# A cross-attention and FFN kernel: K and low-q operands placed by small DMA transfers, another load order, filler transposes and new step orders

### Which function is being tuned?

```python
x = x + xattn(layernorm(x), ctx, ctx, Wq, bq, Wk, bk, Wv, bv, Wo, bo)   # 32 query heads, 8 K/V heads, head size 32
x = x + ffn(layernorm(x), kernel, scale)

# xattn
Q = query @ Wq + bq ; K = key @ Wk + bk ; V = value @ Wv + bv
w = softmax(einsum('bhgqd,bhkd->bhgqk', Q, K) / sqrt(32))
y = einsum('bhgqk,bhkd->bhgqd', w, V) @ Wo + bo

# ffn
out = scale * (concat([x[..., :819], -4 * x[..., 819:]]) @ kernel)
```

### What was edited?

- SyncE issues the first K/V chunk ahead of x, and ScalarE issues the second and third chunk (`load_kvx`).
- TensorE runs 16 warm-up transposes instead of 24, and 28 more behind the first K/V chunk.
- K: ScalarE and VectorE write one tile of 128 rows each, high and low, for each j (`k_split`); SyncE then spreads it into `kpk` by 12 transfers for each j, each of 32 rows x 2 x 128 numbers (`spread_k`). `k_copy` is gone.
- q of the second half (j = 1): VectorE writes the low part of all 128 rows at once (`q_low`); SyncE moves it in two transfers of 64 rows for each g (`move_q`). `q_low` shares memory with `k_split[1]`.
- The step lists of all five engines are in new orders (only SyncE's is shown whole).

```diff
-N_WARM = 24
+N_WARM = 16
+N_FILL = 28
...
 SP_STEPS = (
-    ("load_x", 0), ("load_raw", 0), ("load_raw", 1), ("load_raw", 2), ("load_raw", 3), ("load_raw", 4),
-    ("load_raw", 5), ("load_x", 1), ("load_raw", 6), ("load_raw", 7), ("load_raw", 9), ("load_cols",),
-    ("load_raw", 8), ("load_raw", 10), ("load_raw", 11), ("load_raw", 12), ("load_raw", 13), ("load_raw", 14),
-    ("load_raw", 15), ("load_raw", 16), ("load_raw", 17), ("load_raw", 18), ("load_bo",), ("load_raw", 19),
-    ("load_raw", 20), ("load_raw", 21), ("load_raw", 22), ("load_raw", 23), ("load_raw", 24), ("load_x2", 0),
-    ("load_x2", 1), ("store", 0, 0), ("store", 0, 1), ("store", 1, 0), ("store", 1, 1), ("store", 1, 2),)
+    ("load_raw", 0), ("load_raw", 1), ("load_x", 0), ("load_raw", 4), ("load_raw", 5), ("load_x", 1),
+    ("load_raw", 6), ("load_raw", 7), ("load_raw", 9), ("load_raw", 8), ("load_cols",), ("load_raw", 10),
+    ("load_raw", 11), ("load_raw", 12), ("load_raw", 13), ("load_raw", 14), ("load_raw", 15), ("spread_k", 0),
+    ("load_raw", 16), ("load_raw", 17), ("load_raw", 18), ("spread_k", 1), ("load_raw", 19), ("load_raw", 20),
+    ("load_raw", 21), ("load_raw", 22), ("move_q", 0), ("move_q", 1), ("load_raw", 23), ("move_q", 2),
+    ("move_q", 3), ("load_raw", 24), ("load_bo",), ("load_x2", 0), ("load_x2", 1), ("store", 0, 0),
+    ("store", 0, 1), ("store", 1, 0), ("store", 1, 1), ("store", 1, 2),)
...
 ACT_STEPS = (
-    ("split_hi", 0), ("split_hi", 1), ("split_hi", 2), ("split_hi", 3), ("split_hi", 4), ("split_hi", 5),
-    ("split_hi", 6), ("split_hi", 7), ("xt_out", 0), ("split_hi", 9), ("split_hi", 8), ("xt_out", 1),
-    ("split_hi", 10), ("k_out", 0), ("split_hi", 12), ("split_hi", 11), ("k_out", 1), ("split_hi", 13),
...
+    ("load_kvx", 2), ("load_kvx", 3), ("split_hi", 1), ("split_hi", 0), ("split_hi", 2), ("split_hi", 3),
+    ("split_hi", 4), ("split_hi", 5), ("xt_out", 0), ("split_hi", 6), ("split_hi", 7), ("split_hi", 9),
+    ("split_hi", 8), ("xt_out", 1), ("split_hi", 10), ("k_out", 0), ("split_hi", 11), ("split_hi", 12),
+    ("k_out", 1), ("split_hi", 13), ("split_hi", 14), ("q_out", 0, 0), ("split_hi", 15), ("q_out", 0, 1),
...
+    q_low = [const(f"q_low{i}", [P, TOK], F32R) for i in range(2)]
+    k_split = [at(f"k_split{j}", [P, 2, TOK], F32R, r) for j, r in enumerate((R_PT, cursor[0] - 2 * KB))]
...
-    kv_done, k_hi, k_ready, v_ready = sem("kv_done"), sem("k_hi"), sem("k_ready"), sem("v_ready")
+    kv_done, k_hi, v_ready = sem("kv_done"), sem("k_hi"), sem("v_ready")
     k_low = sem("k_low")
+    k_spread = [sem(f"k_spread{j}") for j in range(J)]
+    q_moved = [sem(f"q_moved{g}") for g in range(G)]
...
+    N_SPREAD = 3 * U4
...
+            def spread_k(j):
+                sp.wait_ge(k_zeroed, j + 1)
+                sp.wait_ge(k_hi, j + 1)
+                sp.wait_ge(k_low, j + 1)
+                for u in range(U4):
+                    own = slice(u * HD, (u + 1) * HD)
+                    low = slice((u + 2) % U4 * HD, ((u + 2) % U4 + 1) * HD)
+                    for rows, part in ((own, HI), (low, HI), (own, LO)):
+                        sp.dma_start(kpk[j][rows, :, u // 2, part, u % 2, :].bitcast(F32),
+                                     k_split[j][own, part, :].rearrange("p (b k) -> p b k", b=NB).bitcast(F32)
+                                     ).then_inc(k_spread[j], 16)
+            def move_q(g):
+                sp.wait_ge(q_ready, q_count(1, g))
+                for tile in range(2):
+                    own, other = half(tile)
+                    sp.dma_start(qy[other, 1, g, tile, :].bitcast(F32),
+                                 q_low[g % 2][own, :].bitcast(F32)).then_inc(q_moved[g], 16)
...
+            def load_kvx(i):
+                _, k, c0, c1 = RAW_CHUNKS[i]
+                act.dma_start(kvx_raw[k][:, c0:c1], kvx[k, :, c0:c1]).then_inc(kvx_loaded[kvx_count(i)], 16)
...
             def k_out(j):
                 act.wait_ge(kv_done, j + 1)
-                act.wait_ge(k_zeroed, j + 1)
                 act.wait_ge(const_loaded, 16)
-                for u in range(U4):
-                    rows = slice(u * HD, (u + 1) * HD)
-                    act.activation(k_block(u, j, HI), k_bank[j][rows, 0:TOK].rearrange("p (b k) -> p b k", b=NB),
-                                   ACT.Identity, bias=cols_s[rows, C_BK + j:C_BK + j + 1]).then_inc(k_hi, 1)
+                act.activation(k_split[j][:, HI, :], k_bank[j][:, 0:TOK], ACT.Identity,
+                               bias=cols_s[:, C_BK + j:C_BK + j + 1]).then_inc(k_hi, 1)
...
             def k_out(j):
                 dve.wait_ge(const_loaded, 16)
-                for u in range(U4):
-                    rows = slice(u * HD, (u + 1) * HD)
-                    dve.wait_ge(k_hi, U4 * j + u + 1)
-                    dve.scalar_tensor_tensor(
-                        out=k_block(u, j, LO), in0=k_bank[j][rows, 0:TOK].rearrange("p (b k) -> p b k", b=NB),
-                        scalar=cols_s[rows, C_BK + j:C_BK + j + 1], in1=k_block(u, j, HI).bitcast(F32),
-                        op0=ALU.add, op1=ALU.subtract).then_inc(k_low, 1)
-            def k_copy(j):
-                dve.wait_ge(k_hi, U4 * (j + 1))
-                for tile in range(2):
-                    own, other = half(tile)
-                    last = dve.tensor_copy(
-                        kpk[j][other, :, tile, HI, :, :].rearrange("p b s k -> p b (s k)"),
-                        kpk[j][own, :, tile, HI, :, :].rearrange("p b s k -> p b (s k)"))
-                last.then_inc(k_ready, 1)
+                dve.wait_ge(k_hi, j + 1)
+                dve.scalar_tensor_tensor(
+                    out=k_split[j][:, LO, :], in0=k_bank[j][:, 0:TOK], scalar=cols_s[:, C_BK + j:C_BK + j + 1],
+                    in1=k_split[j][:, HI, :].bitcast(F32), op0=ALU.add, op1=ALU.subtract).then_inc(k_low, 1)
...
             def q_out(j, g):
                 dve.wait_ge(q_hi, q_count(j, g))
                 m = j * G + g
+                if j == 1:
+                    if g < 2:
+                        dve.wait_ge(k_spread[1], 16 * N_SPREAD)
+                    else:
+                        dve.wait_ge(q_moved[g - 2], 2 * 16)
+                    dve.scalar_tensor_tensor(
+                        out=q_low[g % 2][:, :], in0=q_bank[j][g][:, 0:TOK], scalar=bq_d[:, m:m + 1],
+                        in1=qy[:, j, g, 0, :].bitcast(F32), op0=ALU.add, op1=ALU.subtract).then_inc(q_ready, 1)
+                    return
                 for tile in range(2):
...
+            def warm(n):
+                for _ in range(n):
+                    pe.transpose(x_t[1][:, 0:P], ident[:, :], ident[:, :])
...
             def kv_chunk(k):
...
+                if k == 0:
+                    warm(N_FILL)
...
             def scores(n):
                 b, j, g = UNITS[n]
-                pe.wait_ge(q_ready, q_count(j, g))
+                if j == 0:
+                    pe.wait_ge(q_ready, q_count(j, g))
+                elif b == 0:
+                    pe.wait_ge(q_moved[g], 2 * 16)
                 if (b, g) == (0, 0):
-                    pe.wait_ge(k_low, U4 * (j + 1))
-                    pe.wait_ge(k_ready, j + 1)
+                    pe.wait_ge(k_spread[j], 16 * N_SPREAD)
                 if n == 1:
-                    pe.wait_ge(k_low, U4 * J)
+                    pe.wait_ge(k_low, J)
...
-            for _ in range(N_WARM):
-                pe.transpose(x_t[1][:, 0:P], ident[:, :], ident[:, :])
+            warm(N_WARM)
```

More of the change, by code:

```diff
@@ L82 @@
-POOL_STEPS = (
[L83 to L91, removed]
@@ L94 @@
-ACT_STEPS = (
-    ("split_hi", 0), ("split_hi", 1), ("split_hi", 2), ("split_hi", 3), ("split_hi", 4), ("split_hi", 5),
-    ("split_hi", 6), ("split_hi", 7), ("xt_out", 0), ("split_hi", 9), ("split_hi", 8), ("xt_out", 1),
-    ("split_hi", 10), ("k_out", 0), ("split_hi", 12), ("split_hi", 11), ("k_out", 1), ("split_hi", 13),
[L98 to L104, removed]
@@ L107 @@
-DVE_STEPS = (
[L108 to L125, removed]
@@ new lines @@
+    ("move_q", 3), ("load_raw", 24), ("load_bo",), ("load_x2", 0), ("load_x2", 1), ("store", 0, 0),
+    ("store", 0, 1), ("store", 1, 0), ("store", 1, 1), ("store", 1, 2),)
+POOL_STEPS = (
+    ("split_lo", 2, 0, 1), ("inv_std", 0), ("split_lo", 5, 0, 1), ("inv_std", 1), ("split_lo", 9, 0, 1),
+    ("split_lo", 8, 1, 2), ("split_lo", 10, 1, 2), ("scale_consts",), ("split_lo", 11, 0, 2),
+    ("split_lo", 13, 1, 2), ("split_lo", 15, 1, 2), ("split_lo", 15, 0, 2), ("split_lo", 16, 0, 2),
+    ("normalise", 0), ("normalise", 1), ("split_lo", 17, 1, 2), ("normalise", 2), ("normalise", 3),
+    ("normalise", 4), ("split_lo", 20, 1, 2), ("normalise", 5), ("split_lo", 19, 1, 2), ("split_lo", 18, 0, 2),
+    ("normalise", 6), ("normalise", 7), ("normalise", 8), ("normalise", 9), ("split_lo", 20, 0, 2),
+    ("split_lo", 19, 0, 2), ("normalise", 10), ("normalise", 11), ("normalise", 12), ("split_lo", 22, 1, 2),
```

(73 more changed lines are left out.)

### What did one profiled run look like?

The page is one execution under the profiler, slowest core; times in us unless marked ns, Lnnn a source line. Parts: engine busy times, 40 slices in busy tenths (PEclk is TensorE's granted clock), DMA queues, the critical chain, the costliest instruction groups (busy, mean ns, idle before and its releaser), DMA issues.

```text
span 115.5 us, 1930 instructions; the slowest of 8 cores (113.4 to 115.5 us)
## 1 busy us (share of the span) xinstructions
PE 104.7 (91%) x680; PEld 85.6 (74%) x680; DVE 75.0 (65%) x134; ACT 63.0 (55%) x185; POOL 63.0 (55%) x62
## 2 busy tenths in 40 slices
PE   4936899999999789789899899999999999999991
PEld 4925899998999679688868786858885786555460
DVE  0073657959569999599878985999304737766031
ACT  4024739359997935996999599997211003003000
POOL 7722299740439920657897889949999020030000
PEclk9997559999999999999999999999999999999999
DMA  2899999995838099800008999900000000020222
GB/s 54 200 301 287 325 320 298 321 346 166 307 79 321 9 285 255 341 27 0 6 0 308 196 252 373 329 4 0 3 0 0 6 0 0 0 91 0 91 91 91
DMA packets 6233, 17.56 MB, mean 152 GB/s; under 512 B 592, under 2 KB 1104, under 8 KB 6224
## 3 DMA queue, kind: packets, MB, share of 16 engines
q1 hardware_dynamic: 5184, 15.34, 43.1%
q0 software_dynamic: 1040, 2.10, 6.1%
HBM read 15.34 MB, written 1.05 MB: 142 GB/s over the span
## 4 chain that ended last, share of the span: by engine, by line
PE 51%; DVE 18%; ACT 14%; DMA 7%; issue 7%; SPq 1%; DVEq 0%
PE bank L851 19%; PE bank L883 11%; DMA kvx_raw<-kvx 7%; DVE qy L632 7%; ACT pr L516 6%; PE bank L744 5%; PE bank L755 4%; PE bank L821 4%; DVE kpk L605 3%; ACT kpk L499 3%; ACT wq_s L485 3%; PE bank L833 3%; PE bank L806 2%; DVE nb L640 2%; PE bank L769 2%
## 5 line engine op out<-in xcount | busy, mean ns | idle before, releaser
L784 PE MATMUL bank<-xt,wq_s 128*128 128x256 f32 x192 | 26.1, 287 | 1.5 <-DVE qy L632 1.3
L784 PEld LDWEIGHTS bank<-xt,wq_s 128*128 128x128 f32 x192 | 24.0, 191 | 3.1 <-DVE qy L632 1.8
L516 ACT ACTIVATE pr<-bank,nb 128x128 f32<-128x128 f32 x64 | 22.9, 413 | 5.6 <-DVE nb L640 5.6
L440 POOL TENSOR_TENSOR pr<-pr,rsum 128x512 f32<-128x512 f32 x16 | 18.1, 1139 | 9.2 <-DVE rsum L647 9.2
L851 PE MATMUL bank<-wo_a,qy 128*128 128x512 f32 x60 | 16.3, 403 | 0.3 <-issue 0.3
L516 ACT ACTIVATION_READ_ACCUMULATOR pr<-bank,nb 128x1 f32 x64 | 16.2, 253 | 0.0
L428 POOL TENSOR_TENSOR wq_s<-raw,wq_s 128x512 fp32r<-128x512 f32 (+1 forms) x6 | 10.4, 1749 | 8.3 <-ACT wq_s L485 8.3
L883 PE MATMUL bank<-ffn_s,xnt 128*128 128x512 f16 (+2 forms) x80 | 14.4, 337 | 0.0
L851 PEld LDWEIGHTS bank<-wo_a,qy 128*128 128x128 f32 x60 | 10.6, 188 | 2.6 <-issue 0.5
L485 ACT ACTIVATE kvx_s<-kvx_raw 128x768 fp32r<-128x768 f32 (+2 forms) x9 | 7.0, 774 | 10.1 <-DMA kvx_raw<-kvx 9.9
L883 PEld LDWEIGHTS bank<-ffn_s,xnt 128*128 128x128 f16 x80 | 7.1, 98 | 6.8 <-issue 0.5
(11 more groups left out here) (59 smaller groups left out, 173.2 us busy)
## 6 DMA issues: line engine op xcount, KB each, us to landing
raw<-wq SPq DMA_DIRECT2D x8, 512.0 KB, 14.8
raw<-wo SPq DMA_DIRECT2D x8, 512.0 KB, 6.9
kvx_raw<-kvx SPq DMA_DIRECT2D x7, 384.0 KB, 10.2
ffn_s<-ffn_w POOLq DMA_DIRECT2D x1, 2048.0 KB, 13.1
x_raw<-x SPq DMA_DIRECT2D x2, 512.0 KB, 8.1
x<-x SPq DMA_DIRECT2D x2, 512.0 KB, 7.2
out<-x SPq DMA_DIRECT2D x3, 256.0 KB, 2.0
bo_s<-bo SPq DMA_DIRECT2D x1, 512.0 KB, 5.0
```

Source lines behind the costliest of these rows:

```text
L440: pool.tensor_tensor(pr[n % PR][:, :, :], pr[n % PR][:, :, :], rsum[n % 2][:, :].unsqueeze(2).broadcast_to([P, U4, P]), ALU.mult).then_inc ...
L516: last = act.activation(pr[n % PR][:, u, :], score[n % AHEAD][:, u * P:(u + 1) * P], ACT.Exp, bias=nb[n % AHEAD][:, u:u + 1], accum_out=su ...
L784: last = pe.matmul(q_bank[j][g][:, 0:TOK], wq_s[j][:, k // 2, w_part, k % 2, g * P:(g + 1) * P], xt[:, k, x_part, :], start=k == 0 and (w_ ...
```

### How long did it take before?

| | |
|---|---|
| time, median of 3 runs | 116.8 us (116.68 to 117.17) |
| profiled execution: its own time | 117.27 us |
| profiled execution: span of the slowest core (core 1) | 115.5 us |
| spans of the eight cores 0 to 7 | 113.8, 115.5, 113.4, 114.6, 114.2, 115.1, 115.0, 114.1 us |
| granted TensorE clock of the eight cores | 0.985, 0.970, 1.000, 0.970, 0.985, 0.970, 0.970, 0.985 |
| busy TensorE / VectorE / ScalarE / GpSimd | 104.7 / 75.0 / 63.0 / 63.0 us |

### What was expected?

TensorE was taken as almost without idle time from about 16 us on, leaving the slow start and some middle idle time to gain. 116.8 - 2.0 - 0.7 - 1.3 + 0.5 = 113.3 us, range 110.9 to 116.0 us.

### Faster or slower?

The kernel now needs 4.7% more time.

| | |
|---|---|
| time, median | 122.57 us (121.88 to 122.94) against 116.98 us before (116.68 to 117.17) |
| ratio | 1.047, 95% interval 1.040 to 1.053 |
| profiled execution: its own time | 122.94 us |
| its span, slowest core (core 4) | 121.1 us |
| spans of the eight cores | 118.6, 120.9, 117.2, 119.2, 121.1, 117.8, 118.5, 116.5 us |

The change made the kernel 4.7% slower. The ratios leave out the executions in which the cores of one die lag together at a lower clock (one of the four here), the medians hold them, and the kernel before took 116.98, 116.75 and 116.48 us beside the three sets of runs, so what a part is worth is taken from the ratios. The lines of the page of core 4 that answer to those of before: the 40 slices (of 3.0 us each) and the chain.

What follows compares the result with a forecast made beforehand.

Steps and rivals of the forecast that it cites:

- A start that stays at the high clock is worth about 2 us.: Start of the kernel, TensorE's clock: staying at the high clock instead of about half speed saves 2.0 us.
- The fillers take time, mostly time that is idle now.: Start, TensorE: the filler transposes mostly fall into time now idle; no separate term in the sum.
- The first chunk can begin some 1.5 us earlier: Start, K/V loaded ahead of x: first chunk some 1.5 us earlier, 0.7 us counted, as all data must still arrive.
- The middle was to give 1.3 us: Middle, chain over VectorE and ScalarE: 6.5 us less VectorE work, but only 1.3 us counted, as TensorE waits little for it.
- I charge 0.5 us: SyncE's queue: spreading one j blocks it for 6.3 us and holds back weight loads; charged as 0.5 us lost.
- the strongest way to the other side: Held-back weight loads leave one 6.3 us blockade bare on TensorE, against 4.0 us gained: 119.1 us; chance of slower 0.11.

### Why was the prediction wrong?

The prediction was 113.3 us, 3% faster. Measured were 122.57 us against 116.98 us before, a ratio of 1.047 (1.040 to 1.053).

**The main cause, as the largest single part: 24 small K transfers in SyncE's in-order list.** With the moved low q they took 4.0 us of VectorE's and 3.5 us of ScalarE's work away, and put 17 us of issuing into the queue that also loads the weights. With the K part alone undone (ScalarE and VectorE write the K blocks again, all else new) the kernel took 118.35 us, a ratio of 1.017 in place of 1.047, which is about 3.4 us. The loss came along two paths, which the traces show:

- The last Q-weight load stood behind the first twelve. SyncE issued it at 41.48 us; in the kernel before its issue ended at 28.55 us, and with the one load moved ahead it was issued at 31.68 us. It landed at 47.48 us, and TensorE had been out of work since 47.57 us and got it back, split, at 50.46 us, at half clock. With that one load moved ahead the ratio was 1.035 (1.025 to 1.044), a gain that is barely clear of the noise.
- What was left then was the landing of the transfers themselves: TensorE waited for them at the first scores (0.2 to 1.7 us by core) and, through the low q of the second half of the Q projection (j = 1), for the second twelve (1.3 to 1.6 us). On the slowest core, once the fillers were gone as well, these waits were 2.5 us and 1.9 us. With the load moved and no fillers, undoing the K transfers took the ratio from 1.016 to 1.0055.

**The fillers are the second cause, and part of a start that is longer as a whole.** Without the 28 filler transposes the kernel took 119.88 us, a ratio of 1.028. With both the K part and the fillers undone it took 116.95 us, a ratio of 1.0055. So the K part is worth 2.3 to 2.9 points and the fillers 1.2 to 1.9 points, by which of them is undone first, and half a per cent is left.

**What this half per cent hides.** In the medians of the eight cores the Q projection started at 29.2 us after the change and at 25.2 us before it, 4.0 us later, and what follows took 89.3 against 89.0 us. With K part and fillers undone it still started 2.3 us later (27.5 us), but what follows took only 87.1 us, 1.9 us less than before the change. So a start that begins late costs about 2 us beside the fillers, and something that was left in, the moved low q or the new step orders, gives almost as much back. These figures are from one profiled execution of each kernel.

Point by point:

- *"A start that stays at the high clock is worth about 2 us."* This step failed, and it was the largest term. It took a difference between cores (113.4 us at a clock of 1.000, 115.5 us at 0.970) for something that the fillers would bring. The granted clock was low in the start after the change too, 0.50 at 10 to 15 us against 0.51 before. TensorE had been idle for 5.4 us ahead of the first K/V matmul, where no filler stood: 16 warm-up transposes ended at 5.3 us, and the fillers came behind the first chunk. The slowest core had a mean clock of 0.944, below the 0.970 of before. With 24 warm-up transposes, x first, no fillers and the weight load moved, the first six K/V matmuls did take 0.98 us or less on every core, in place of 1.65 us on seven of eight with 16 of them; but the mean clock of the slowest core was 0.971 in place of 0.993, and the time was the same.
- *"The fillers take time, mostly time that is idle now."* This step failed: they stood ahead of work that was ready. The second chunk had been split by 12.61 us, the fillers began at 13.37 us and took 4.29 us. Without them, the weight load moved in both, the first Q matmul came 1.1 us earlier (medians of the eight cores, 27.4 and 28.5 us), and the ratio fell from 1.035 to 1.016. Some of what they took was idle time after all, as TensorE then waited 0.82 and 0.87 us elsewhere in the start (slowest core).
- *"The first chunk can begin some 1.5 us earlier"*, with K/V ahead of x. It began later on every core: median 10.0 us against 7.5 us. Moving the first chunk ahead of x in the queue was not enough, since ScalarE now split its second part (128 KB) first, and that part landed at 8.9 us. The first part (256 KB) had landed 6.0 us after its issue at 0.73 us, so it lay unsplit for about 2.2 us, which is an estimate of what the order of the two splits cost on that core. The next two chunks, 768 KB from ScalarE's queue, were under way at the same time. The Trainium skill, "DMA: Bandwidth & Descriptors", section "Issuing engines are not separate DMA queues", says that transfers issued by different engines end up on the same 16 DMA engines and that issuing them from several saves issue time only. The trace agrees as far as it goes: with two issuing engines the 128 KB part took 7.7 us from issue to landing, with one 6.9 us (slowest core of each kernel). How much the second issuing engine did was not tested by itself.
- *The middle was to give 1.3 us*, from 6.5 us less VectorE work. The placing of K and low q did shrink by 6.5 us (13.2 to 6.7 us), VectorE's busy time by 4.0 us, as its low splits of K/V and Q weights took longer (11.2 to 15.0 us, groups that overlap in part). But TensorE's waits for the low q, 2.2 us in all, gave way to waits for transfers: in the slowest core 2.9 us for the weight chunk and 1.4 us for K. The kernel with the K work back on VectorE, 75.3 us busy, was about 3.4 us faster than the one with 71.0 us.
- *"I charge 0.5 us"* for the blockade of SyncE. This is the step that failed by most in what the runs show. The mechanism was named, and even written down as the strongest way to the other side, with 119.1 us; its size was taken as small without asking which load stands behind the transfers and when its data is needed. An issue took 0.70 us on average, gaps included, not 0.52 us, and the batch could not begin before K was ready at 33.0 us. Undone, the K part gave back about 3.4 us. That warning's time, 119.1 us, fell short as well: it set 4.0 us of gains against the blockade, of which the traces show at most the 1.9 us behind the start of the Q projection.

**Why undoing the start as well brought nothing in the time.** With the load moved, no fillers and the start of the kernel before (x first, all loads by SyncE, 24 warm-up transposes) the kernel took 118.36 us, against 118.47 us with the new start. The median span of the cores was 1.6 us shorter (113.7 against 115.3 us), the slowest core's only 0.5 us (116.2 against 116.7 us): that core waited 3.7 us for its second and third chunk and, in the middle, 4.4 us for K transfers and for the low q behind them. The metric takes the slowest core, and the better start did not reach it. Why that core differed was not tested.

**What stays open.** The last half per cent (ratio 1.0055 with K part and fillers undone) is what the later start costs less what the moved low q and the new step orders give. These were not separated. The old start was not tried without the K transfers; by the figures above (a start 2.3 us later, all that follows 1.9 us shorter than before) that kernel might be faster than the one before.

### What carries over to other kernels?

Moving placement work from a compute engine to small transfers is not free when the engine that issues them also feeds the weights: count the issues (here 24 at about 0.7 us), find when the first one may leave, and look up which load stands behind the last one and when its data is wanted. A waiting step in an in-order queue holds back all that follows it, so loads whose slot is free belong ahead of it. Fillers that stand ahead of work that is ready cost time (28 transposes here, 1.2 to 1.9% of the kernel); whether they would have paid in the gap that the trace shows ahead of the first K/V matmul was not tried. And when several parts change at once, look at the stages one by one: a small rest in the time can be a loss and a gain of 2 us each.

### What did the runs show of the hardware that was not expected?

- The eight cores start their first K/V matmul at quite different times, 6.2 to 8.7 us before the change and 8.6 to 11.0 us after it, in one and the same program. The slowest core had one of the later starts both times (8.7 and 10.7 us), so its profile alone makes the start look worse than it is on most cores.
- An issue of a transfer of 32 partitions between two tiles in SBUF took SyncE 0.60 us as a rule, with single ones of up to 2.23 us in the runs; on the slowest core after the change it landed 2.7 us after the issue in the median, 7.3 us at most. Before, six issues of whole K/V tiles took 3.13 us together.
- The clock fell to half also in the middle of the kernel: after TensorE had waited 2.9 us, six matmuls took 1.65 us at 50.46 us. The granted clock of that core was 0.50 from 50 to 55 us and 0.85 from 55 to 60 us. By these shares the wait cost about as much again in slow matmuls, which is an estimate: (1 - 0.50) x 5 + (1 - 0.85) x 5 = 3.25 us.
